# A graph network on one core: the first stage's VectorE steps take four groups in place of three, GpSimd takes two small operations and a table, and h gets four buffers

## The chip, the core and the metric

The kernel runs on one core of a Trainium2 chip. The metric is the device time of one execution in microseconds (us). A core has TensorE (PE in the profile, its weight loads PEld), VectorE (DVE), ScalarE (ACT), GpSimd (POOL) and SyncE (SP, which here only issues DMAs), each with its own stream of instructions; they meet through semaphores.

## What is computed

Two residual blocks of a graph network over 50,000 nodes of 128 features. Cut to what the changed stage serves:

```python
h = jnp.maximum(_layernorm(x), 0.0)            # pre-norm and relu
x = x + _L0_gnn_ref(h, ...)                    # its first act: layer_norm(h, ln1_g, ln1_b),
                                               # then attention over edges, skip, gate, MLP
h = jnp.maximum(_layernorm(x), 0.0)
x = x + _L1_gnn_ref(h, ...)                    # second graph layer
```

The first stage makes z, the two norms one after the other without g and b (these are folded into the weights): z = norm(relu(norm(x))). It also keeps a table of each row's first scale and offset (`stats`), from which a later stage makes h again.

## The kernel before

The program is a row of phases, with a barrier of all engines between them. The first phase is the one that is changed. It goes over the nodes in NGN = 49 groups of 1024 rows; a group is a tile of 128 partitions x G = 8 rows x 128 features (512 KB), and each engine treats it as 8 instructions of 128x128. Every engine runs its own software pipeline, written by the helper `pipeline(eng, n, depth, half, ways)`: in step s it does the parts of `half` for groups s, s-1, s-2 and so on, up to `depth` of them. There are 8 steps written out, then a loop of four steps a turn, then written-out steps again. Nothing else sets the order: each engine takes its instructions as they stand, and waits where a semaphore says so.

The parts of the first stage:

- SP (`nodes_a_sync`, lines 283 to 300, depth 5): in step s it loads x of group s into one of four buffers `xa`, once ScalarE has made h of group s-4 (`h_ready`); then it waits until z of group s-4 is whole (`za_ready` from ScalarE, `zd_ready` from VectorE) and stores it to `z_table`. So the load of group s+1 stands in SP's stream behind the store of group s-4.
- VectorE (`nodes_a_vector`, depth 3): for x of group s `bn_stats` x8 (L314), `bn_aggr` x8 (L319), minus the mean (`minus`, L324), variance plus eps (`var`, L325); for group s-2 the second offset (L332), the eighth row of z (L346), and a copy of scales and offsets into `stats` (L349); for h of group s-1 `bn_stats`, `bn_aggr`, the second variance (L328) and the first offset (L332).
- GpSimd (`nodes_a_gpsimd`, depth 2): two powers of -1/2 a group (L360).
- ScalarE (`nodes_a_scalar`, depth 2): in step s relu(x - mean) of group s, the tile `ha` with two buffers (8 instructions, L385), then rows 0 to 6 of z of group s-1 (7 instructions, L393), the tile `za` with two buffers.

After VectorE's last step of this pipeline the same phase prepares indices and weights (lines 463 to 546), and the barrier follows.

Of the kernel before, what the change touches and what calls it, by code (L numbers as in the profile page):

```python
# [29 lines left out]
ALU = mybir.AluOpType  # L30
ACT = mybir.ActivationFunctionType
AX = mybir.AxisListType

P = 128
D = 128
# [4 lines left out]
G = 8  # L40
# [8 lines left out]
EPS = 1e-5  # L49
# [66 lines left out]
def build(nc, x, src, dst, ea, ln1g, ln1b, wq, bq, wk, bk, wv, bv, we, wskip, bskip, wbeta,  # L116
          ln2g, ln2b, w1, b1, w2, b2, wl, bl, out):
    N, E = x.shape[0], src.shape[0]
    NGN = -(-N // GR)
# [31 lines left out]
    with ExitStack() as top:  # L151
        def sb(name, shape, dt=F32, ctx=top):
            return ctx.enter_context(nc.sbuf_tensor(name, shape, dt))
# [18 lines left out]
        held = sem("held")  # L172
# [9 lines left out]
        stats = sb("stats", [P, NGN, 4, G])  # L182
        stats2 = sb("stats2", [P, NGN, 2, G])
        deg = sb("deg", [P, HI])
        wq_t = sb("wq_t", [P, D])
# [16 lines left out]
        half_neg = sb("half_neg", [P, 512])  # L202
# [8 lines left out]
        with phase() as (ctx, t, s):  # L211
# [58 lines left out]
            var = t("vara", [P, 2, 2, G])  # L270
            norm = t("norma", [P, 4, 4, G])
            minus = t("minus", [P, 4, G])
            x_in, z_out = [s(f"xa_in{n}") for n in range(WAYS)], [s(f"za_out{n}") for n in range(2)]
            bn_done, aggr_done, var_ready, rstd_ready, norm_ready = (
                [s(f"a_{name}{n}") for n in range(2)] for name in ("bn_done", "aggr_done", "var_ready", "rstd_ready", "norm_ready"))
            minus_ready = s("a_minus_ready")
# [29 lines left out]
            def nodes_a_vector(dve):  # L306
                v = nc.vector

                def moments(g, slot, which, rows, ready):

                    par = slot % 2
                    for k in range(G):
                        ready(k)
                        last = v.bn_stats(six[:, which, par, k], rows[:, k])  # L314
                    last.then_inc(bn_done[which], 1)
                    dve.wait_ge(bn_done[which], g + 1)
                    hold(dve, held)
                    for k in range(G):
                        last = v.bn_aggr(mv[:, which, par, k], six[:, which, par, k])  # L319
                    last.then_inc(aggr_done[which], 1)  # L320
                    dve.wait_ge(aggr_done[which], g + 1)
                    at_least(dve, rstd_ready[which], g - 1)
                    if which == 0:
                        v.tensor_scalar(minus[:, slot], mv[:, 0, par, :, 0], -1.0, None, ALU.mult).then_inc(minus_ready, 1)  # L324
                        v.tensor_scalar(var[:, 0, par], mv[:, 0, par, :, 1], EPS, None, ALU.add).then_inc(var_ready[0], 1)  # L325
                    else:

                        v.scalar_tensor_tensor(var[:, 1, par], var[:, 0, par], EPS, mv[:, 1, par, :, 1], ALU.mult, ALU.add).then_inc(var_ready[1], 1)  # L328

                def offset(g, slot, which):  # L330
                    dve.wait_ge(rstd_ready[which], g + 1)
                    v.scalar_tensor_tensor(norm[:, slot, 2 * which + 1], mv[:, which, slot % 2, :, 0], -1.0,  # L332
                                           norm[:, slot, 2 * which], ALU.mult, ALU.mult).then_inc(norm_ready[which], 1)

                def half(new, mid, old):
                    if new:
                        g, slot, use = new
                        dve.wait_ge(x_in[slot], 16 * (use + 1))
                        moments(g, slot, 0, x_sb[:, slot], lambda k: None)
                    if old:  # L340
                        g, slot, use = old
                        offset(g, slot, 1)
                        dve.wait_ge(norm_ready[1], g + 1)
                        at_least(dve, z_out[slot % 2], 16 * (2 * use + slot // 2))
                        for k in range(ZA, G):
                            last = v.tensor_scalar(z_sb[:, slot % 2, k], h_sb[:, slot % 2, k], norm[:, slot, 2, k:k + 1],  # L346
                                                   norm[:, slot, 3, k:k + 1], ALU.mult, ALU.add)
                        last.then_inc(zd_ready, 1)
                        v.tensor_copy(stats[:, bass.ds(g, 1)].rearrange("p a b c -> p (a b) c"), norm[:, slot]).then_inc(stats_kept, 1)  # L349
                    if mid:  # L350
                        g, slot, use = mid
                        moments(g, slot, 1, h_sb[:, slot % 2], lambda k: dve.wait_ge(h_ready, 2 * g + k // 4 + 1) if k % 4 == 0 else None)
                        offset(g, slot, 0)
                pipeline(dve, NGN, 3, half, WAYS)

            def nodes_a_gpsimd(pool):
                def power(g, slot, which):
                    pool.wait_ge(var_ready[which], g + 1)
                    at_least(pool, stats_kept, g - 3)
                    nc.gpsimd.tensor_tensor(norm[:, slot, 2 * which], var[:, which, slot % 2], half_neg[:, 0:G], ALU.pow).then_inc(rstd_ready[which], 1)  # L360

                def half(new, mid):
                    if new:
                        power(new[0], new[1], 0)
                        if isinstance(new[0], int) and new[0] == 3:
# [7 lines left out]
                    if mid:  # L373
                        power(mid[0], mid[1], 1)
                pipeline(pool, NGN, 2, half, WAYS)

            def nodes_a_scalar(act):
                def half(mid, old):
                    if mid:
                        g, slot, use = mid  # L380
                        act.wait_ge(minus_ready, g + 1)
                        at_least(act, zd_ready, g - 1)
                        at_least(act, za_ready, g - 1)
                        for k in range(G):
                            last = nc.scalar.activation(h_sb[:, slot % 2, k], x_sb[:, slot, k], ACT.Relu, bias=minus[:, slot, k:k + 1])  # L385
                            if k % 4 == 3:
                                last.then_inc(h_ready, 1)
                    if old:
                        g, slot, use = old
                        act.wait_ge(norm_ready[1], g + 1)  # L390
                        at_least(act, z_out[slot % 2], 16 * (2 * use + slot // 2))
                        for k in range(ZA):
                            last = nc.scalar.activation(z_sb[:, slot % 2, k], h_sb[:, slot % 2, k], ACT.Identity, bias=norm[:, slot, 3, k:k + 1],  # L393
                                                        scale=norm[:, slot, 2, k:k + 1])
# [577 lines left out]
        with phase() as (ctx, t, s):  # L972
            ps = lambda name: ctx.enter_context(nc.psum_tensor(name, [P, 512], F32))
            WAYS = 4
# [210 lines left out]
            with block:  # L1185
# [176 lines left out]
                def _(dve):  # L1362
# [12 lines left out]
                    def half(load, fetch, prep, gating, mlp, ending, last):  # L1375
                        if fetch:
                            g, slot, use, ring, lap = fetch
                            at_least(dve, S["h_ready"], g - WAYS + 1)
                            v.tensor_copy(norm[:, ring], stats[:, bass.ds(g, 1), 0:2].rearrange("p a b c -> p (a b) c")).then_inc(S["tab_ready"], 1)
# [378 lines left out]
```

## Time and profile before

| | us |
|---|---|
| median of 3 runs (lowest to highest) | 3342.05 (3335.20 to 3350.62) |
| the profiled execution | 3360.67 |
| its span | 3359.0 |
| VectorE's last instruction of the first stage's pipeline begins at | 305.35 |
| first gather of the next phase begins at | 331.44 |

| window from the span's start | VectorE busy | ScalarE busy | GpSimd busy | DMA share |
|---|---|---|---|---|
| 60 to 285 us | 203.83 | 197.39 | 124.04 | 0.50 |
| 285 to 330 us | 36.95 | 19.77 | 9.97 | 0.27 |

The profiled execution is one of its own and 18.6 us above the median. A count behind an x in a row of the trace is of instructions that follow one another. What stands in brackets behind a row is how long the engine stood idle before it, and what ended that. VectorE's instructions overlap: the next starts before the last has ended, so steps are measured from start to start.

### The profile page before, as it was taken

How to read it: one execution, taken by the hardware profiler on the slowest of the kernel's cores; microseconds unless marked ns; L12 is line 12 of the kernel's file. 1: busy time of each engine (PE TensorE's matmuls, PEld its weight loads, DVE VectorE, ACT ScalarE, POOL GpSimd, SP SyncE). 2: the span in 40 equal slices, each digit the busy share in tenths (PEclk: the TensorE clock that was granted, in tenths of full speed). 3: DMA queues.
4: the chain of work that ended last, by engine and by line, in shares of the span. 5: the costliest groups of instructions: out<-in, count | busy, mean ns of one | idle time of the engine just before them, and what ended most of it. 6: DMA issues, size and time to landing. Idle time of an engine off the chain costs nothing. (4 is left out here: it accounts for less than half of the span.)

```text
span 3359.0 us, 56125 instructions
## 1 busy us (share of the span) xinstructions
PE 2214.6 (66%) x13730; PEld 1818.9 (54%) x13730; DVE 2175.1 (65%) x8781; ACT 1733.2 (52%) x4320; POOL 2336.3 (70%) x2233
## 2 busy tenths in 40 slices
PE   0001799999999898199999999983444443445454
PEld 0001788888888887066666666663333333434443
DVE  8998466666666666388888888861111114777777
ACT  7885344444444444189999899871111112333333
POOL 5553777777777775377777777737777765777776
PEclk9999899999999999599999999995555555555656
DMA  6444344454444554445555555525676763566676
GB/s 203 175 175 132 110 146 144 148 162 146 144 145 144 150 152 124 100 144 163 160 161 161 154 161 162 159 79 119 133 132 131 132 125 110 136 145 132 139 145 125
DMA packets 275065, 479.47 MB, mean 143 GB/s; under 512 B 58867, under 2 KB 167808, under 8 KB 274896
## 3 DMA queue, kind: packets, MB, share of 16 engines
q1 hardware_dynamic: 204838, 343.25, 33.4%
q0 software_dynamic: 63424, 133.57, 19.5%
q10 hardware_dynamic: 6682, 1.46, 0.2%
q14 instruction: 97, 0.79, 0.1%
q8 instruction: 24, 0.39, 0.1%
HBM read 293.32 MB, written 186.18 MB: 143 GB/s over the span
## 5 line engine op out<-in xcount | busy, mean ns | idle before, releaser
L1651 POOL DMA_INDIRECT aggc<-rows,node_row x392 | 424.3, 1082 | 122.4 <-issue 119.2
L1227 POOL DMA_INDIRECT agg<-rows,at_n x392 | 400.7, 1022 | 114.0 <-issue 113.5
L643 POOL DMA_INDIRECT zs<-z_table,src_col x392 | 375.5, 958 | 145.8 <-issue 138.1
L1490 POOL DMA_INDIRECT h2s<-h_table,src_col x392 | 371.7, 948 | 129.6 <-issue 106.7
L643 POOL DMA_INDIRECT zd<-z_table,dst_col x392 | 375.7, 958 | 119.5 <-issue 119.5
L1535 PE MATMUL p_sum<-h2s,same 128*128 128x129 f32 x784 | 207.1, 442 | 305.1 <-DMA h2s<-h_table,src_col 170.9
L1281 PE MATMUL p_f<-w_t,act 128*128 128x128 f32 x3136 | 376.2, 278 | 0.0
L1281 PEld LDWEIGHTS p_f<-w_t,act 128*128 128x128 f32 x3136 | 357.5, 192 | 22.2 <-issue 22.2
L1271 PE MATMUL p_f<-z_t,w_t 128*128 128x512 f32 x784 | 352.2, 602 | 14.9 <-ACT z_t L1319 13.6
L1535 PEld LDWEIGHTS p_sum<-h2s,same 128*128 128x128 f32 x784 | 176.4, 326 | 335.7 <-issue 251.3
L1522 DVE TENSOR_SCALAR same<-dst_sb,dst_g 128x128 f32<-128x128 uint16 x392 | 83.6, 303 | 399.0 <-DMA dst_sb<-dst 374.6
L1546 ACT ACTIVATE rows_sb<-p_sum 128x258 f32<-128x258 f32 x196 | 75.6, 386 | 428.1 <-PE p_sum L1535 416.3
L1323 ACT ACTIVATE act<-p_f,b_col 128x512 f32<-128x512 f32 x392 | 267.4, 682 | 25.4 <-PE p_f L1271 12.0
L1668 ACT ACTIVATE h2c<-x1c,normc 128x128 f32<-128x128 f32 x392 | 156.0, 480 | 239.3 <-DVE dinv_g L1708 210.5
L360 POOL TENSOR_TENSOR norma<-vara,half_neg 128x8 f32<-128x8 f32 x98 | 160.4, 1637 | 136.3 <-DVE vara L328 72.6
L1271 PEld LDWEIGHTS p_f<-z_t,w_t 128*128 128x128 f32 x784 | 146.2, 191 | 192.2 <-issue 163.9
L1688 PE MATMUL p_mt<-ident,mixed 128*128 128x128 f32 x392 | 88.5, 400 | 234.4 <-DVE mixed L1714 234.4
L813 ACT ACTIVATE v_sb<-p_v 128x264 f32<-128x264 f32 x196 | 76.5, 390 | 307.8 <-PE p_v L735 294.6
L1694 PE MATMUL p_w<-wl_t,m_t 128*128 128x128 f32 x784 | 180.4, 423 | 60.7 <-DVE total L1723 38.8
L885 DVE TENSOR_TENSOR q_sb<-p_qk,bq_row 128x256 f32<-128x256 f32 x196 | 82.5, 421 | 206.3 <-PE p_qk L728 202.4
L1694 PEld LDWEIGHTS p_w<-wl_t,m_t 128*128 128x128 f32 x784 | 168.8, 327 | 77.4 <-ACT m_t L1675 77.4
L556 PE MATMUL pset<-ident,srcf 98*128 98x98 f32 x4 | 1.6, 404 | 312.6 <-DVE dstf L467 308.9
(316 smaller groups left out, 6418.7 us busy)
## 6 DMA issues: line engine op xcount, KB each, us to landing
rows<-rows_sb SPq DMA_DIRECT2D x49, 576.0 KB, 3.8
skip_table<-skip_sb SPq DMA_DIRECT2D x49, 516.0 KB
skipb<-skip_table SPq DMA_DIRECT2D x49, 516.0 KB, 4.2
h_table<-h2b SPq DMA_DIRECT2D x49, 516.0 KB, 2.7
rows<-rows_sb SPq DMA_DIRECT2D x49, 516.0 KB
xa<-in_x_dram SPq DMA_DIRECT2D x49, 512.0 KB, 3.6
z_table<-za SPq DMA_DIRECT2D x49, 512.0 KB, 2.9
zn<-z_table SPq DMA_DIRECT2D x49, 512.0 KB
```

What stands on the lines that cost most here:

```text
L360: nc.gpsimd.tensor_tensor(norm[:, slot, 2 * which], var[:, which, slot % 2], half_neg[:, 0:G], ALU.pow).then_inc(rstd_ready[which], 1)
L643: pool.indirect_dma_start(out=to[:, slot, k], out_offset=None, in_=z_table, in_offset=bass.IndirectOffsetOnAxis(ap=col[:, g * G + k:g * G ...
L1227: pool.indirect_dma_start(out=agg[:, ring, k], out_offset=None, in_=rows0, in_offset=bass.IndirectOffsetOnAxis(ap=at_n[:, ring, k:k + 1], ...
L1271: t_.matmul(p_f1[c][:, :], w1_t[:, c * P:(c + 1) * P], z2_t[:, q].rearrange("p a b -> p (a b)"), start=True, stop=True).then_inc(S["f1_don ...
L1281: last = t_.matmul(p_f2[q][:, k * D:(k + 1) * D], act1[:, q, c, k * P:(k + 1) * P], w2_t[:, c], start=False, stop=(k == 3 and c == 3))
L1323: a.activation(act1[:, q, c], p_f1[c][:, :], ACT.Relu, bias=b1_col[:, c:c + 1]).then_inc(S["f1_copied"], 1)
L1490: pool.indirect_dma_start(out=h2s[:, slot, k], out_offset=None, in_=h2_table, in_offset=bass.IndirectOffsetOnAxis(ap=src_col[:, g * G + k: ...
L1535: last = nc.tensor.matmul(p_sum[u][:, j * ROW1:(j + 1) * ROW1], same[:, slot, 2 * u + j], h2s[:, slot, 2 * u + j], start=True, stop=True)
L1651: pool.indirect_dma_start(out=agg[:, slot, k], out_offset=None, in_=rows1, in_offset=bass.IndirectOffsetOnAxis(ap=node_row[:, g, k:k + 1], ...
L1668: last = a.activation(h2[:, slot % 2, k], x1_sb[:, slot, k], ACT.Relu, bias=norm[:, slot, 1, k:k + 1], scale=norm[:, slot, 0, k:k + 1])
L1688: last = t_.transpose(p_mt[q][:, k * P:(k + 1) * P], mixed[:, 4 * q + k], ident[:])
L1694: last = t_.matmul(p_w[q][:, k * D:(k + 1) * D], m_t[:, q, k], wl_t[:], start=True, stop=True)
```

## The change

VectorE's pipeline has depth 4. What it does in step s is now: `bn_stats` of x of group s (function `begin`); `bn_aggr` and the second variance of group s-2 (`finish`, "late"); `bn_aggr` and minus the mean of group s; second offset and eighth z row of group s-3; `bn_stats` of h of group s-1. The addition of eps to the first variance, the first offset and the copy into the table leave VectorE. GpSimd adds eps, takes the power straight into the table and multiplies it with `minus` there; of the late group it adds eps squared (VectorE's `var` leaves that out now) and takes the power. ScalarE makes h of group s and z of group s-3. `ha` has four buffers, the tables `stats` and `norma` two rows in place of four. SP's function isn't touched.

```diff
-            x_sb, h_sb, z_sb = t("xa", [P, WAYS, G, D]), t("ha", [P, 2, G, D]), t("za", [P, 2, G, D])
+            x_sb, h_sb, z_sb = t("xa", [P, WAYS, G, D]), t("ha", [P, WAYS, G, D]), t("za", [P, 2, G, D])
...
+                    if late:
+                        g, slot, use = late
+                        at_least(dve, norm_ready, g - 1)
+                        finish(g, slot, 1)
+                        at_least(dve, eps_added[1], g - 1)
+
+                        v.scalar_tensor_tensor(var[:, slot % 2], mv[:, 0, slot % 2, :, 1], EPS, mv[:, 1, slot % 2, :, 1],
+                                               ALU.mult, ALU.add).then_inc(var_ready, 1)
+                    if new:
+                        g, slot, use = new
+                        at_least(dve, eps_added[0], g - 1)
+                        at_least(dve, var_ready, g - 1)
+                        hold(dve, held)
+                        finish(g, slot, 0)
+                        at_least(dve, stats_kept, g - WAYS + 1)
+                        v.tensor_scalar(minus[:, slot], mv[:, 0, slot % 2, :, 0], -1.0, None, ALU.mult).then_inc(minus_ready, 1)
...
-                        v.tensor_copy(stats[:, bass.ds(g, 1)].rearrange("p a b c -> p (a b) c"), norm[:, slot]).then_inc(stats_kept, 1)
...
-                pipeline(dve, NGN, 3, half, WAYS)
+                pipeline(dve, NGN, 4, half, WAYS)
...
+                        nc.gpsimd.tensor_scalar(spread[:], mv[:, 0, slot % 2, :, 1], EPS, None, ALU.add).then_inc(eps_added[0], 1)
+                        pool.wait_ge(eps_added[0], g + 1)
+                        nc.gpsimd.tensor_tensor(kept[:, 0], spread[:], half_neg[:, 0:G], ALU.pow).then_inc(rstd_ready[0], 1)
+                        pool.wait_ge(rstd_ready[0], g + 1)
+                        pool.wait_ge(minus_ready, g + 1)
+                        nc.gpsimd.tensor_tensor(kept[:, 1], kept[:, 0], minus[:, slot], ALU.mult).then_inc(stats_kept, 1)
...
-                pipeline(act, NGN, 2, half, WAYS)
+                pipeline(act, NGN, 4, lambda new, mid, late, old: half(new, old), WAYS)
```

ScalarE at the start of the stage, before (`ha` is h, `za` is z):

```order
L385 ACTIVATE ha<-xa,minus 128x128 [waits a_minus_ready]
L385 ACTIVATE ha<-xa,minus 128x128 x7
L385 ACTIVATE ha<-xa,minus 128x128 [waits a_minus_ready]
L385 ACTIVATE ha<-xa,minus 128x128 x7
L393 ACTIVATE za<-ha,norma 128x128 [waits a_norm_ready1]
L393 ACTIVATE za<-ha,norma 128x128 x6
L385 ACTIVATE ha<-xa,minus 128x128 [waits a_za_ready,a_zd_ready,a_minus_ready]
```

And after:

```order
L401 ACTIVATE ha<-xa,minus 128x128 [waits a_minus_ready]
L401 ACTIVATE ha<-xa,minus 128x128 x7
L401 ACTIVATE ha<-xa,minus 128x128 [waits a_minus_ready]
L401 ACTIVATE ha<-xa,minus 128x128 x7
L401 ACTIVATE ha<-xa,minus 128x128 [waits a_minus_ready]
L401 ACTIVATE ha<-xa,minus 128x128 x7
L401 ACTIVATE ha<-xa,minus 128x128 [waits a_minus_ready]
L401 ACTIVATE ha<-xa,minus 128x128 x7
L409 ACTIVATE za<-ha,norma 128x128 [waits a_norm_ready]
L409 ACTIVATE za<-ha,norma 128x128 x6
```

The first z stood behind the second h; now it stands behind the fourth.

VectorE, from h of one group to x of the next, before (`six` holds the statistics of eight rows, `mva` mean and variance):

```order
L314 BN_STATS six<-ha 128x6 [waits a_h_ready]
L314 BN_STATS six<-ha 128x6 x3
L319 BN_AGGR mva<-six 128x2 [waits a_bn_done1]
L319 BN_AGGR mva<-six 128x2 x7
L328 SCALAR_TENSOR_TENSOR vara<-vara,mva 128x8 [waits a_rstd_ready1,a_aggr_done1]
L332 SCALAR_TENSOR_TENSOR norma<-mva,norma 128x8 [waits a_rstd_ready0]
L314 BN_STATS six<-xa 128x6 [waits xa_in1]
L314 BN_STATS six<-xa 128x6 x7
L319 BN_AGGR mva<-six 128x2 [waits a_bn_done0]
```

And after:

```order
L312 BN_STATS six<-ha 128x6 x3
L312 BN_STATS six<-xa 128x6 [waits xa_in1]
L312 BN_STATS six<-xa 128x6 x7
L319 BN_AGGR mva<-six 128x2 [waits a_norm_ready,a_bn_done1]
L319 BN_AGGR mva<-six 128x2 x7
L334 SCALAR_TENSOR_TENSOR vara<-mva 128x8 [waits a_eps_added1,a_aggr_done1]
L319 BN_AGGR mva<-six 128x2 [waits a_eps_added0,a_var_ready,a_bn_done0]
L319 BN_AGGR mva<-six 128x2 x7
L343 TENSOR_SCALAR minus<-mva 128x8 [waits a_stats_kept,a_aggr_done0]
L347 SCALAR_TENSOR_TENSOR norma<-mva,norma 128x8 [waits a_rstd_ready1]
```

The aggregation of h now stands between the statistics of the next x and their aggregation, ahead of `minus`.

SP, in both programs alike (`brow` and `wb` are small loads of weights):

```order
L300 DMA z_table<-za 128x1024 [waits a_za_ready,a_zd_ready]
L286 DMA xa<-in_x_dram 128x1024 [waits a_h_ready]
L289 DMA brow<-in_L_gnn_b_dram 128x128
L289 DMA brow<-in_L_gnn_W_b_dram 128x128
L289 DMA wb<-in_L_gnn_Wbeta_dram 128x384
L300 DMA z_table<-za 128x1024 [waits a_za_ready,a_zd_ready]
```

The store ahead is that of the first group, the load that of the sixth. Nothing moved here; what the store waits for is made in another step of ScalarE.

## Rows read from the trace of the kernel before

**Rows 1.** Busy time by stretch: us, then engines in order, clock, DMA share, GB/s.

```profile
60.00:285.00 225.00, 0.00 (x0) 0.00 (x0) 203.83 (x1470) 197.39 (x566) 124.04 (x76) 1.00 0.50 177
```

**Rows 2.** Waits from 60 to 285 us: total us, times, longest.

```profile
ACT za L393 <- DVE norma L332: 23.6, 38, 1.0
DVE mva L319 <- DVE six L314: 11.4, 73, 0.2
DVE six L314 <- issue: 2.3, 9, 0.3
```

**Rows 3.** Timeline of one step: start us, duration us, instruction, idle before.

```profile
161.31 1.64 DVE L314 BATCH_NORM_STATS2 six<-xa 128x6 f32<-128x128 f32 x8
...
161.56 0.35 SPq L300 DMA_DIRECT2D z_table<-za  x1
162.60 0.34 SPq L286 DMA_DIRECT2D xa<-in_x_dram  x1
163.11 0.64 DVE L319 BATCH_NORM_AGGREGATE mva<-six 128x2 f32<-128x6 f32 x8 [0.16 <-DVE six L314]
163.78 0.17 DVE L324 TENSOR_SCALAR minus<-mva 128x8 f32<-128x8 f32 x1
163.87 0.16 DVE L325 TENSOR_SCALAR vara<-mva 128x8 f32<-128x8 f32 x1
163.94 0.16 DVE L332 SCALAR_TENSOR_TENSOR norma<-mva,norma 128x8 f32<-128x8 f32 x1
164.19 1.64 POOL L360 TENSOR_TENSOR norma<-vara,half_neg 128x8 f32<-128x8 f32 x1 [1.15 <-DVE vara L325]
164.21 2.80 ACT L393 ACTIVATE za<-ha,norma 128x128 f32<-128x128 f32 x7 [0.41 <-DVE norma L332]
164.24 0.35 DVE L346 TENSOR_SCALAR za<-ha,norma 128x128 f32<-128x128 f32 x1
164.50 0.17 DVE L349 COPY stats<-norma 128x32 f32 x1
164.59 1.64 DVE L314 BATCH_NORM_STATS2 six<-ha 128x6 f32<-128x128 f32 x8
...
167.07 0.17 DVE L328 SCALAR_TENSOR_TENSOR vara<-vara,mva 128x8 f32<-128x8 f32 x1
167.12 2.44 ACT L385 ACTIVATE ha<-xa,minus 128x128 f32<-128x128 f32 x8
...
167.23 1.64 DVE L314 BATCH_NORM_STATS2 six<-xa 128x6 f32<-128x128 f32 x8
...
167.35 0.35 SPq L300 DMA_DIRECT2D z_table<-za  x1
168.07 0.34 SPq L286 DMA_DIRECT2D xa<-in_x_dram  x1
```

**Rows 4.** The tile `xa` from 60 to 285 us: its loads (first and last start) and their landing.

```profile
L286 SPq DMA_DIRECT2D xa<-in_x_dram x38: 337/338/343, 60.4 to 281.5; - x38
...
DMA to landing us min/median/max: 3.4/3.6/4.3
```

**Rows 5.** GpSimd's groups by form, whole span: count, busy us, mean ns, idle before.

```profile
L360 POOL TENSOR_TENSOR norma<-vara,half_neg 128x8 f32<-128x8 f32 x98 | 160.4, 1637 | 136.3 <-DVE vara L328 72.6 <-DVE vara L325 63.7
...
L1223 POOL COPY at_n<-node_row 128x8 int32 x36 | 6.5, 182 | 0.0
```

**Rows 6.** Timeline where two powers run back to back, and VectorE beside them.

```profile
31.20 3.28 POOL L360 TENSOR_TENSOR norma<-vara,half_neg 128x8 f32<-128x8 f32 x2
32.91 0.17 DVE L332 SCALAR_TENSOR_TENSOR norma<-mva,norma 128x8 f32<-128x8 f32 x1 [1.65 <-POOL norma L360]
...
33.38 0.17 DVE L349 COPY stats<-norma 128x32 f32<-128x32 f32 x1
```

**Rows 7.** Timeline: last x of the stage, and VectorE's last instruction of the pipeline.

```profile
292.39 1.64 DVE L314 BATCH_NORM_STATS2 six<-xa 128x6 f32<-128x128 f32 x8
...
305.35 0.18 DVE L349 COPY stats<-norma 128x32 f32<-128x32 f32 x1
```

More of the change, by code:

```diff
@@ L307, in nodes_a_vector, with begin, finish @@
                 v = nc.vector
-                def moments(g, slot, which, rows, ready):
-                    par = slot % 2
+                def begin(g, slot, which, rows, ready):
                     for k in range(G):
                         ready(k)
-                        last = v.bn_stats(six[:, which, par, k], rows[:, k])
+                        last = v.bn_stats(six[:, which, slot % 2, k], rows[:, k])
                     last.then_inc(bn_done[which], 1)
+                def finish(g, slot, which):
                     dve.wait_ge(bn_done[which], g + 1)
@@ L318, in moments, with half @@
                     for k in range(G):
-                        last = v.bn_aggr(mv[:, which, par, k], six[:, which, par, k])
+                        last = v.bn_aggr(mv[:, which, slot % 2, k], six[:, which, slot % 2, k])
                     last.then_inc(aggr_done[which], 1)
                     dve.wait_ge(aggr_done[which], g + 1)
[L322 to L335, printed above, removed]
+                def half(new, mid, late, old):
                     if new:
@@ L338, in half @@
                         dve.wait_ge(x_in[slot], 16 * (use + 1))
-                        moments(g, slot, 0, x_sb[:, slot], lambda k: None)
+                        begin(g, slot, 0, x_sb[:, slot], lambda k: None)
+                    if late:
[5 more added lines that the diff above has]
+                                               ALU.mult, ALU.add).then_inc(var_ready, 1)
@@ L343, in half @@
-                        dve.wait_ge(norm_ready[1], g + 1)
+                        dve.wait_ge(rstd_ready[1], g + 1)
+                        v.scalar_tensor_tensor(norm[:, slot, 1], mv[:, 1, slot % 2, :, 0], -1.0, norm[:, slot, 0],
+                                               ALU.mult, ALU.mult).then_inc(norm_ready, 1)
+                        dve.wait_ge(norm_ready, g + 1)
                         at_least(dve, z_out[slot % 2], 16 * (2 * use + slot // 2))
                         for k in range(ZA, G):
-                            last = v.tensor_scalar(z_sb[:, slot % 2, k], h_sb[:, slot % 2, k], norm[:, slot, 2, k:k + 1],
-                                                   norm[:, slot, 3, k:k + 1], ALU.mult, ALU.add)
+                            last = v.tensor_scalar(z_sb[:, slot % 2, k], h_sb[:, slot, k], norm[:, slot, 0, k:k + 1],
+                                                   norm[:, slot, 1, k:k + 1], ALU.mult, ALU.add)
@@ L348, in half @@
                         last.then_inc(zd_ready, 1)
-                        v.tensor_copy(stats[:, bass.ds(g, 1)].rearrange("p a b c -> p (a b) c"), norm[:, slot]).then_inc(stats_kept, 1)
                     if mid:
                         g, slot, use = mid
-                        moments(g, slot, 1, h_sb[:, slot % 2], lambda k: dve.wait_ge(h_ready, 2 * g + k // 4 + 1) if k % 4 == 0 else None)
-                        offset(g, slot, 0)
-                pipeline(dve, NGN, 3, half, WAYS)
+                        begin(g, slot, 1, h_sb[:, slot], lambda k: dve.wait_ge(h_ready, 2 * g + k // 4 + 1) if k % 4 == 0 else None)
@@ L356, in nodes_a_gpsimd, with half @@
+                pipeline(dve, NGN, 4, half, WAYS)
             def nodes_a_gpsimd(pool):
[L357 to L362, printed above, removed]
-                    if new:
-                        power(new[0], new[1], 0)
-                        if isinstance(new[0], int) and new[0] == 3:
+                def half(new, late):
+                    if new:
+                        g, slot, use = new
+                        kept = stats[:, bass.ds(g, 1)].rearrange("p a b c -> p (a b) c")
+                        pool.wait_ge(aggr_done[0], g + 1)
+                        hold(pool, held)
+                        nc.gpsimd.tensor_scalar(spread[:], mv[:, 0, slot % 2, :, 1], EPS, None, ALU.add).then_inc(eps_added[0], 1)
[4 more added lines that the diff above has]
+                        nc.gpsimd.tensor_tensor(kept[:, 1], kept[:, 0], minus[:, slot], ALU.mult).then_inc(stats_kept, 1)
+                        if isinstance(g, int) and g == 3:
@@ L372, in half @@
                             pool.dma_start(eaw[:], ea_pad.rearrange("(b r e) j -> r b (e j)", b=NB, r=RB)).then_inc(edges_in, 16)
-                    if mid:
-                        power(mid[0], mid[1], 1)
-                pipeline(pool, NGN, 2, half, WAYS)
+                    if late:
+                        g, slot, use = late
+                        pool.wait_ge(var_ready, g + 1)
+                        at_least(pool, rstd_ready[1], g)
+                        hold(pool, held)
+                        nc.gpsimd.tensor_scalar(var[:, slot % 2], var[:, slot % 2], EPS * EPS, None, ALU.add).then_inc(eps_added[1], 1)
+                        pool.wait_ge(eps_added[1], g + 1)
+                        at_least(pool, za_ready, g - WAYS + 1)
+                        at_least(pool, zd_ready, g - WAYS + 1)
+                        nc.gpsimd.tensor_tensor(norm[:, slot, 0], var[:, slot % 2], half_neg[:, 0:G], ALU.pow).then_inc(rstd_ready[1], 1)
+                pipeline(pool, NGN, 3, lambda new, mid, late: half(new, late), WAYS)
             def nodes_a_scalar(act):
-                def half(mid, old):
-                    if mid:
-                        g, slot, use = mid
+                def half(new, old):
+                    if new:
+                        g, slot, use = new
                         act.wait_ge(minus_ready, g + 1)
-                        at_least(act, zd_ready, g - 1)
-                        at_least(act, za_ready, g - 1)
+                        at_least(act, zd_ready, g - WAYS + 1)
+                        at_least(act, za_ready, g - WAYS + 1)
                         for k in range(G):
-                            last = nc.scalar.activation(h_sb[:, slot % 2, k], x_sb[:, slot, k], ACT.Relu, bias=minus[:, slot, k:k + 1])
+                            last = nc.scalar.activation(h_sb[:, slot, k], x_sb[:, slot, k], ACT.Relu, bias=minus[:, slot, k:k + 1])
                             if k % 4 == 3:
@@ L1378, in half @@
                             at_least(dve, S["h_ready"], g - WAYS + 1)
-                            v.tensor_copy(norm[:, ring], stats[:, bass.ds(g, 1), 0:2].rearrange("p a b c -> p (a b) c")).then_inc(S["tab_ready"], 1)
+                            v.tensor_copy(norm[:, ring], stats[:, bass.ds(g, 1)].rearrange("p a b c -> p (a b) c")).then_inc(S["tab_ready"], 1)
                         if ending:
```

21 lines of the change are left out of this document (10 added, 11 removed).

## The prediction

> **What bounds the stage now.** I read first the busy time by stretch, then the waits, then the timeline of one step. From 60 to 285 us VectorE is busy 203.8 of 225 us and ScalarE 197.4, the DMA engines half of the time [rows 1]. The waits say which of the two leads: ScalarE waits for VectorE 38 times, 23.6 us in all, while VectorE waits only for its own results, 11.4 us, and for its loop, 2.3 us [rows 2]. No wait for x is among VectorE's rows in this stretch. So VectorE bounds the stage. Loads of x start at 60.4 us and the last of 38 at 281.5 us [rows 4]: 221.1 / 37 = 5.97 us a step. The step shown takes 167.23 - 161.31 = 5.92 us [rows 3].
>
> **What the change takes off VectorE.** From start to start [rows 3]: eps 0.07 (163.87 to 163.94), the first offset 0.08 (the two operations between 167.07 and 167.23), the copy 0.09 (164.50 to 164.59): 0.24 us. Two waits of 0.16 us for its own `bn_stats` go, since 0.6 us or more of other work now lies between: 0.32. Against that, `bn_aggr` of x now waits until the late variance just ahead of it has landed: 0.17 us of that operation plus a few hundredths, where a start-to-start step is 0.08, so +0.12, and some more instructions that only wait, which I put at 0.05 to 0.1. VectorE's step falls from 5.97 to about 5.6. ScalarE needs 2.44 + 0.11 + 2.80 + 0.11 = 5.46 us (0.11 is the gap 167.01 to 167.12) and a little for its loop: about 5.6 too. By these two engines alone the stage would gain 0.37 x 48 = 18 us.
>
> **What the change does to the loads.** SP's stream stays: the load of group s+1 stands behind the store of group s-4, which waits for its z. Now ScalarE makes that z in its step s-3. After the change it makes z of group s-4 in step s-1, behind h of group s-1. So x of group s+1 is asked for only when ScalarE has finished its step s-1, and VectorE needs it at the start of step s+1. The fourfold `ha` lets z come later, and SP hands this delay on to x, whose own buffer has long been free. This closes a ring over two steps, and its length is a sum of rows. From the landing of x of group g:
> - `bn_stats` of x 1.60, late `bn_aggr` 0.67, late variance until landed 0.20, `bn_aggr` of x 0.67, and waiting instructions 0.15: 3.3 us until `minus` starts (163.11 to 163.78 is 0.67; 1.60 is 1.64 less some overlap) [rows 3];
> - from the start of a small VectorE result to ScalarE's start, as 163.94 to 164.21: 0.27;
> - h of group g 2.44, gap 0.11, z of group g-3 2.80: 5.35. VectorE's second offset is issued right behind `minus` and hidden by h;
> - from the end of z to SP's store: 167.01 to 167.35, 0.34;
> - from the store's issue to the load's: 0.72 in the later step, 1.04 in the one at the loop's edge [rows 3]; between them, nearer the lower, 0.83;
> - from issue to landing of x: 3.4 to 4.3, median 3.6, each with a store just ahead of it as here [rows 4].
>
> Together 3.3 + 0.27 + 5.35 + 0.34 + 0.83 + 3.6 = 13.7 us, and then it is x of group g+2 that has landed. Two such rings, odd and even groups, run beside each other; a step takes half, 6.85 us. That is longer than what VectorE or ScalarE need (5.6), so the ring decides, with or without the 0.4 us that VectorE gains. Its low end is 13.1 (3.1, 0.27, 5.3, 0.32, 0.72, 3.4), its high end 14.5 (landing 4.3 each time).
>
> **GpSimd.** It gets three small operations a group beside two powers of 1.64 us [rows 5]. None is in the trace; the nearest rows are a copy of the same size, 0.18 us, and the power itself, 1.64 us. I take 0.3, since only the power has a long inner computation: 3.28 + 0.9 + about 0.6 for waits on its own results = 4.8 us a step. The late power must be there a step after the aggregation that feeds it, 6.85 us later. Hidden. It would decide from (6.85 - 3.28 - 0.6) / 3 = 1.0 us each.
>
> **Contention.** A power starts at 164.19 in the step shown, and VectorE's eighth z row (0.35 us) and copy (0.17 us) run inside its 1.64 us [rows 3]. In [rows 6] two powers run from 31.20 to 34.48; a two-input operation of VectorE starts at 32.91 and a copy at 33.38, 0.17 us each, as everywhere else. No blocking is seen. [...]
>
> The new add and multiply aren't in the trace, so that VectorE is shut out stays as a rival below.
>
> [...]
>
> **The rest.** Nothing in the later phases changes but a copy out of the table with its source now contiguous; nothing is counted for it. The preparation that follows on VectorE and the barrier stand behind VectorE's last step, so a delay of the stage reaches the end in full.
>
> **The sum.** The first load that is chained is that of the sixth group; by the same rows, with one step of delay to fill the pipeline, it is used about where it is now, within 2 us; I take 1 us sooner. From there to x of the last group are 43 steps: now 43 x 5.96 = 256.3 us. After, 21 rings of 13.7 and one step of 5.6, as the two rings run close behind each other: 293.3. Plus 37.0. The drain from the last x to VectorE's end is 13.0 us now [rows 7]; it gets one more step without x, but with GpSimd in its way: late aggregation, powers 1.64 and their waits, final z: about 13.8. Plus 0.8. In all 37.0 - 1.0 + 0.8 = 37 us, against the profiled execution's own 3360.7: 3397.5. That is 1.1%. The profiled execution is 18.6 us above the median of 3342.05; against the median it is 3379.
>
> **The rivals.**
> - *The loads stay in time.* Then VectorE and ScalarE set 5.6 us and the time is 3342 - 18 = 3324. For it: no wait for x in 225 us now [rows 2]. Against it: the ring would have to be 11.2 us, which leaves landing 1.1 us, and no row of 38 is below 3.4. Chance 0.06.
> - *The ring is shorter than I add it up,* 11.6 to 12.7 us, because something in it overlaps that I put in a row; the gain and the wait nearly cancel, 3335 to 3358, about 3350. Chance 0.08.
> - *The ring decides.* 3379; by its ends, 21 rings of 13.1 or of 14.5 us, 3366 to 3396. Chance 0.77.
> - *VectorE is shut out by a GpSimd operation once a step,* for a power's length: its step is 5.6 + 1.64 = 7.2 us, longer than the ring; (7.2 - 5.97) x 48 = 59, so 3401. Against it [rows 6]. Chance 0.05.
> - *GpSimd becomes the bound.* If each small operation costs what a power does, its step is 3.28 + 4.92 + 0.6 = 8.8 us, and the time 3342 + 2.8 x 48 = 3478. It decides from 1.0 us each on. Against it: the copy at 0.18 us. Chance 0.04.
>
> That the change doesn't do what it says I don't count as a case of its own: the order of instructions shows it.
>
> **How the numbers follow.** The likeliest case gives 3379. The range takes in its ends, a few us of scatter between runs (the three lie 15 us apart) and the shut-out case: 3358 to 3402. It leaves out the two gain cases and the GpSimd bound, 0.18. A measurement of this kernel can tell about 0.5% from no change, 17 us. Faster by more than that is the first rival, 0.06. Within it is the second, 0.08. Slower is the rest, 0.77 + 0.05 + 0.04 = 0.86.
>
> **What would show it.** Between 60 and 300 us VectorE's `bn_stats` of x waits for the DMA of x in nearly every step, 1.0 to 1.5 us each, some 50 us in all; that row isn't there now. Loads of x start about 6.85 us apart. In the timeline each load follows at once behind the z store that ScalarE has just ended. ScalarE waits for `minus` 1.2 us or more a step. VectorE's busy time falls by some 8 to 15 us, its small operations keep 0.17 us, and GpSimd's step ends well before the next begins. I am wrong if the loads come 5.6 us apart (then landing or SP's order isn't as I read it), if the wait ahead of the second offset, for the late power, leads the list (then GpSimd decides), or if a VectorE operation beside GpSimd's takes 1 us or more.

## The result and the profile after

| | before | after |
|---|---|---|
| median of 35 runs each, us | 3340.68 (3331.51 to 3362.15) | 3358.51 (3351.90 to 3376.48) |
| profiled execution, us | 3360.67 | 3366.05 |
| first gather of the second phase (`zs`) starts at, us | 331.4 | 371.2 |
| gathers of the third phase (`agg`), first to last, us | 1396.0 to 2199.7: 803.7 | 1437.6 to 2225.6: 788.0 |
| VectorE busy, us | 2175.1 | 2164.9 |

The changed kernel is slower: ratio 1.0056, 95% interval 1.0045 to 1.0066, some 18 us. One execution of experiment 6, at 11491 us beside nine others of 3332 to 3355, is left out of its ratio. The forecast was 3379, 37 us slower. The first stage lost about what was forecast, and a later phase, of which the forecast said that it stays, gave 16 us back.

**The first stage.** The waits of the changed kernel from 60 to 285 us (total us, times, longest), which answer to [rows 2]:

```profile
POOL spread L367 <- DVE mva L319: 70.9, 33, 3.9
ACT ha L401 <- DVE minus L343: 58.2, 33, 3.5
DVE six L312 <- DMA xa<-in_x_dram: 39.0, 19, 2.9
DVE mva L319 <- DVE vara L334: 11.6, 33, 0.4
```

The third line is new: VectorE waits for the load of x. The first two only follow from it, since GpSimd and ScalarE wait for VectorE. The stretch's busy times, as [rows 1], and the loads of x, as [rows 4]:

```profile
60.00:285.00 225.00, 0.00 (x0) 0.00 (x0) 168.44 (x1188) 169.30 (x495) 132.68 (x165) 1.00 0.43 151
```

```profile
L286 SPq DMA_DIRECT2D xa<-in_x_dram x32: 337/338/352, 66.5 to 277.6; - x32
...
DMA to landing us min/median/max: 3.3/3.6/4.2
```

A load lands as fast as before, but the loads come (277.6 - 66.5) / 31 = 6.81 us apart in place of 5.97. VectorE and ScalarE are both busy for three quarters of the time: no engine bounds the stage any more. The timeline, as [rows 3], shows what does:

```profile
162.21 0.24 POOL L367 TENSOR_SCALAR spread<-mva 128x8 f32<-128x8 f32 x1 [0.76 <-DVE mva L319]
...
164.60 2.78 ACT L409 ACTIVATE za<-ha,norma 128x128 f32<-128x128 f32 x7
...
165.09 1.67 POOL L390 TENSOR_TENSOR norma<-vara,half_neg 128x8 f32<-128x8 f32 x1
166.61 1.65 DVE L312 BATCH_NORM_STATS2 six<-xa 128x6 f32<-128x128 f32 x8 [2.30 <-DMA xa<-in_x_dram]
167.72 0.35 SPq L300 DMA_DIRECT2D z_table<-za  x1
...
168.44 0.34 SPq L286 DMA_DIRECT2D xa<-in_x_dram  x1
...
170.10 0.17 DVE L343 TENSOR_SCALAR minus<-mva 128x8 f32<-128x8 f32 x1
170.20 0.17 DVE L347 SCALAR_TENSOR_TENSOR norma<-mva,norma 128x8 f32<-128x8 f32 x1
170.26 0.24 POOL L367 TENSOR_SCALAR spread<-mva 128x8 f32<-128x8 f32 x1 [3.50 <-DVE mva L319]
170.44 2.44 ACT L401 ACTIVATE ha<-xa,minus 128x128 f32<-128x128 f32 x8 [3.06 <-DVE minus L343]
170.52 0.34 DVE L352 TENSOR_SCALAR za<-ha,norma 128x128 f32<-128x128 f32 x1 [0.15 <-DVE norma L347]
170.69 1.70 POOL L369 TENSOR_TENSOR stats<-spread,half_neg 128x8 f32 x1 [0.19 <-POOL spread L367]
...
172.33 1.63 DVE L312 BATCH_NORM_STATS2 six<-xa 128x6 f32<-128x128 f32 x8
...
172.79 2.78 ACT L409 ACTIVATE za<-ha,norma 128x128 f32<-128x128 f32 x7
...
175.94 0.35 SPq L300 DMA_DIRECT2D z_table<-za  x1
...
176.76 0.34 SPq L286 DMA_DIRECT2D xa<-in_x_dram  x1
...
180.57 1.64 DVE L312 BATCH_NORM_STATS2 six<-xa 128x6 f32<-128x128 f32 x8 [2.59 <-DMA xa<-in_x_dram]
```

Follow the ring from 166.61: x has landed; `minus` 3.49 us later; ScalarE makes h, then z of an older group, which ends at 175.57; SP stores it at 175.94 and only then, at 176.76, asks for the next x but one, which lands 3.8 us later, at 180.57. That is 13.96 us for two steps. The x of the step between (172.33) belongs to the other ring and doesn't wait here; how the wait is shared between the two rings differs from execution to execution (experiment 9).

GpSimd's groups in the same stretch (count, busy us, mean ns, idle before), which answer to [rows 5]:

```profile
L369 POOL TENSOR_TENSOR stats<-spread,half_neg 128x8 f32 x33 | 55.3, 1676 | 6.0 <-POOL spread L367 6.0
L390 POOL TENSOR_TENSOR norma<-vara,half_neg 128x8 f32<-128x8 f32 x33 | 55.0, 1667 | 6.5 <-POOL vara L386 5.9
L386 POOL TENSOR_SCALAR vara<-vara 128x8 f32<-128x8 f32 x33 | 7.9, 241 | 2.8
...
L372 POOL TENSOR_TENSOR stats<-stats,minus 128x8 f32 x33 | 6.7, 203 | 6.1 <-POOL stats L369 6.1
```

The small operations cost 0.24 and 0.20 us. No engine other than GpSimd itself waits for any of them in this stretch.

**The stage's ends.** The sixth group's x, the last x, and VectorE's last instruction, as [rows 7]:

```profile
34.48 1.65 DVE L312 BATCH_NORM_STATS2 six<-xa 128x6 f32<-128x128 f32 x8 [0.85 <-DMA xa<-in_x_dram]
...
330.77 1.64 DVE L312 BATCH_NORM_STATS2 six<-xa 128x6 f32<-128x128 f32 x8 [2.52 <-DMA xa<-in_x_dram]
...
345.00 0.35 DVE L352 TENSOR_SCALAR za<-ha,norma 128x128 f32<-128x128 f32 x1 [0.87 <-DMA z_table<-za]
```

**The third phase.** VectorE's waits there, in the kernel before (1396 to 2226 us) and in the changed one (1437 to 2252 us):

```profile
DVE normb L1379 <- issue: 36.9, 8, 5.2
DVE x1b L1372 <- PE p_f L1281: 17.4, 18, 3.3
```

```profile
DVE x1b L1388 <- PE p_f L1297: 38.0, 48, 3.2
```

"issue" is time in which the engine waited for nothing that the profile shows. `normb` is the first instruction of VectorE's loop in this phase, four groups a turn; the stop is there once a turn. One of them, in the kernel before:

```profile
1696.68 0.69 DVE L1372 TENSOR_TENSOR x1b<-p_f,x_xl 128x512 f32<-128x512 f32 x1
1701.90 0.35 DVE L1379 COPY normb<-stats 128x16 f32 x1 [4.53 <-issue]
```

And the queue q14, of the kind `instruction` (packets, MB), from 1600 to 2226 us before and from 1640 to 2252 us after:

```profile
q14 instruction: 45, 0.37, 0.2%
```

```profile
q14 instruction: 5, 0.04, 0.0%
```

Forty packets fewer, five for each of eight turns. Three of the five come close to the stop; from 1697 to 1703 us, around the stop shown above, in the kernel before:

```profile
q14 instruction: 3, 0.02, 1.7%
```

That the engine stops there to fetch code is inferred from the two coming together: eight stops of 4.6 us in the mean and five packets a turn before, none of either in the changed kernel. There a turn of four groups takes 66.1 us in place of 68.0, and VectorE waits for TensorE instead (38.0 us in place of 17.4). Nothing in the source of this loop was changed, but for the shape of the table that it reads.

### The profile page after: what moved, and what is told of

Read it like the earlier page. It is cut to its first block and busy times, and to the rows that moved or that the text cites. A ratio compares the mean times of both kernels' runs of the same rounds, so it can differ in the third digit from the quotient of the medians.

```text
span 3364.3 us, 56412 instructions
## 1 busy us (share of the span) xinstructions
PE 2211.7 (66%) x13730; PEld 1819.4 (54%) x13730; DVE 2164.9 (64%) x8634; ACT 1728.7 (51%) x4320; POOL 2367.1 (70%) x2380
## 5 line engine op out<-in xcount | busy, mean ns | idle before, releaser
L1243 POOL DMA_INDIRECT agg<-rows,at_n x392 | 414.2, 1057 | 113.6 <-issue 113.1
L1667 POOL DMA_INDIRECT aggc<-rows,node_row x392 | 402.9, 1028 | 122.4 <-issue 119.2
L1287 PE MATMUL p_f<-z_t,w_t 128*128 128x512 f32 x784 | 351.4, 601 | 15.7 <-ACT z_t L1335 12.0
L1704 PEld LDWEIGHTS p_mt<-ident,mixed 128*128 128x128 f32 x392 | 71.2, 210 | 225.8 <-DVE mixed L1730 191.4
```

The lines of the kernel that those rows point to most:

```text
L1243: pool.indirect_dma_start(out=agg[:, ring, k], out_offset=None, in_=rows0, in_offset=bass.IndirectOffsetOnAxis(ap=at_n[:, ring, k:k + 1], ...
L1287: t_.matmul(p_f1[c][:, :], w1_t[:, c * P:(c + 1) * P], z2_t[:, q].rearrange("p a b -> p (a b)"), start=True, stop=True).then_inc(S["f1_don ...
L1667: pool.indirect_dma_start(out=agg[:, slot, k], out_offset=None, in_=rows1, in_offset=bass.IndirectOffsetOnAxis(ap=node_row[:, g, k:k + 1], ...
L1704: last = t_.transpose(p_mt[q][:, k * P:(k + 1) * P], mixed[:, 4 * q + k], ident[:])
```

## Experiments

Two theories for the first stage: the ring through SP's order (load of x behind the store of z, z behind h on ScalarE), or something in VectorE's and GpSimd's new work. Two for the third phase: the place of VectorE's code, or the table's new layout.

**1. The changed kernel, with the store one step later on SP.** Nothing but the place of the store against the load is altered.

```diff
-                pipeline(sp, NGN, 5, lambda load, a, b, c, old: half(load, old), WAYS)
+                pipeline(sp, NGN, 6, lambda load, a, b, c, d, old: half(load, old), WAYS)
```

> The changed kernel, SP's pipeline one deeper: in step s it stores z of group s-5, so a load of x stands behind a z that is one step older. Ring theory: a turn of about 13.8 us now spans three steps (4.6 us a step) and no longer decides; VectorE and ScalarE do, at 5.6 to 5.7 us. The wait for the load of x (39.0 us from 60 to 285 us in the changed kernel) goes, the stage shortens by 43 x 1.15 = 49 us against the changed kernel. Rival, GpSimd's chain or a shut-out of VectorE sets the step: it stays near 6.8 us and the wait only changes its name.

Measured: 3312.38 us against 3341.33, ratio 0.9908 (0.9895 to 0.9921). Its waits from 60 to 250 us:

```profile
POOL spread L367 <- DVE mva L319: 30.5, 34, 1.1
ACT ha L401 <- DVE minus L343: 14.9, 34, 0.7
DVE mva L319 <- DVE vara L334: 11.9, 34, 0.4
```

The wait for x is gone, loads come 5.59 us apart, and the first gather of the next phase starts at 313.2 us: 58 us earlier than in the changed kernel (49 was expected), 18 earlier than before. The ring is shown. And so is what the change is worth without it: of the 5.6 us that VectorE and ScalarE were said to need, 5.59 came. This version is faster than both kernels. Of its 29 us against before only the 18 us of the first stage are the change's own worth there; it also runs the third phase without stops (gathers over 786.9 us in place of 803.7).

**2. The kernel before, with the store two steps sooner.** The ring is made in a kernel that has none of the change.

```diff
-                pipeline(sp, NGN, 5, lambda load, a, b, c, old: half(load, old), WAYS)
+                pipeline(sp, NGN, 3, lambda load, a, old: half(load, old), WAYS)
```

> The kernel before, SP's pipeline of depth 3 in place of 5: it stores z of group s-2 ahead of the load of group s+1. Ring theory: a load then waits for z of group s-2, that ScalarE makes after VectorE's second offset in step s; from x to that offset 2.63 us, 0.27 to ScalarE, z 2.80, store 0.34, load 0.83, landing 3.6 = 10.5 us for ONE step in place of 5.97; about 47 x 4.5 = 210 us slower than before, and VectorE waits for the load of x some 4.5 us each step. Rival, the order of SP's stream doesn't matter since the loads' buffers are free: no change.

Measured: 3547.05 us, ratio 1.0626 (1.0611 to 1.0641), 206 us slower; 210 was worked out from the rows of the kernel before. In the timeline:

```profile
165.96 1.65 DVE L314 BATCH_NORM_STATS2 six<-xa 128x6 f32<-128x128 f32 x8 [4.32 <-DMA xa<-in_x_dram]
...
168.96 2.80 ACT L393 ACTIVATE za<-ha,norma 128x128 f32<-128x128 f32 x7 [5.02 <-DVE norma L332]
...
172.09 0.35 SPq L300 DMA_DIRECT2D z_table<-za  x1
...
172.93 0.34 SPq L286 DMA_DIRECT2D xa<-in_x_dram  x1
...
176.57 1.64 DVE L314 BATCH_NORM_STATS2 six<-xa 128x6 f32<-128x128 f32 x8 [4.50 <-DMA xa<-in_x_dram]
```

10.61 us from x to x, by the terms: 3.00 to z, 2.80, 0.33, 0.84, 3.64.

**3. The kernel before, with the store one step sooner** (depth 4). It tells a ring from a loss that grows with each step.

```diff
-                pipeline(sp, NGN, 5, lambda load, a, b, c, old: half(load, old), WAYS)
+                pipeline(sp, NGN, 4, lambda load, a, b, old: half(load, old), WAYS)
```

> The kernel before, SP's pipeline of depth 4 in place of 5: it stores z of group s-3 ahead of the load of group s+1. Ring theory: the same turn of about 10.5 us as with depth 3, now over two steps, 5.25 us each, less than VectorE's 5.97, so it doesn't decide: no wait for x of note, time within 5 us of before. Rival, what counts is how long ahead a load is issued, and the loss grows with each step that it comes nearer: a third to a half of the 206 us lost with depth 3.

Measured: 3343.36 us against 3334.86, ratio 1.0032 (1.0019 to 1.0045), 8 us where 5 was the limit. But the stage isn't where they are: VectorE waits for no x from 60 to 285 us, and the first gather starts at 331.8 us, as before. The ring of 10.6 us (measured in experiment 2) over two steps is shorter than two steps of VectorE, 2 x 5.97 = 11.9 us, and costs the stage nothing. In its profile the first gather of the last phase starts at 2793.7 us, against 2796.6 in the kernel before, so no phase ahead of it is slower there; where the 8 us of the medians lie stays open.

**4. The changed kernel, 40 memsets longer on VectorE.** They run from 1.12 to 2.14 us, while it waits for the first x, which it starts on at 4.16 us (at 4.21 in the changed kernel). By the count behind this experiment the third phase's loop (301 instructions) then starts as many instructions from the program's beginning as in the kernel before, 1588 in place of 1548. That count leaves out branches and the instructions that do nothing but wait for a semaphore. With them the loop is 349 long and starts after 1781 instructions before, 1752 after the change and 1792 here; experiments 10 to 12 come back to this.

```diff
                     v.memset(zrow[:], 0.0).then_inc(pads_set, 1)
+                    for n in range(40):
+                        v.memset(spare[:, n:n + 1], 0.0)
```

> The changed kernel with 40 one-element memsets on VectorE while it waits for the first x: its program ahead of the third phase's loop is then as long as in the kernel before. Theory of code loading: the stops of 4.4 to 4.7 us at VectorE's first instruction after the loop's jump in the third phase (8 of them, 36.9 us, in the kernel before, none in the changed one), and the 40 more packets of the instruction queue there, hang on where the code stands; they come back, and the third phase is 16 us longer: 3374 us. Rival, they come from something else in the change (the table's layout, which the first instruction after the jump reads, or memory addresses): nothing comes back, 3358 us. The stage itself keeps 6.8 us a step.

Measured: 3362.52 us, ratio 1.0073 (1.0061 to 1.0085). The stops are back, and so are the packets:

```profile
DVE normb L1398 <- issue: 28.7, 8, 4.7
```

```profile
q14 instruction: 97, 0.79, 0.1%
```

So the stops hang on where the code stands. Their price didn't come as expected: they last 3.6 us in the mean in place of 4.6, the gathers span 793.0 us, 5 more than in the changed kernel and not 16, and the median is 3363 where 3374 was expected.

**5. The kernel before, 88 memsets longer.** The table's layout is the old one. By the first count the loop then starts after 1588 + 88 = 1676 instructions, 128 more than in the changed kernel (1548). That a shift by 128 keeps the kind was an assumption here; experiments 6 and 7 measured it.

```diff
                     v.memset(zrow[:], 0.0).then_inc(pads_set, 1)
+                    for n in range(88):
+                        v.memset(spare[:, n:n + 1], 0.0)
```

> The kernel before with 88 one-element memsets on VectorE at its start: 40 instructions short of 128 more. [...]

Measured: 3323.85 us, ratio 0.9945 (0.9932 to 0.9958). Its instruction queue over the whole span and its gathers of the third phase:

```profile
q14 instruction: 58, 0.48, 0.0%
```

```profile
L1230 POOL DMA_INDIRECT agg<-rows,at_n x392: 943/947/1992, 1397.2 to 2184.8; - x196
```

No stops, gathers over 787.6 us in place of 803.7, and 17.5 us off the whole kernel, by instructions that do nothing. The table's layout is out as a cause: it is the old one here.

**6 and 7. A shift by 128 instructions of both kernels.** The same loop of memsets with 128.

```diff
                     v.memset(zrow[:], 0.0).then_inc(pads_set, 1)
+                    for n in range(128):
+                        v.memset(spare[:, n:n + 1], 0.0)
```

> [...] Theory, the stops depend on where the loop stands within packets: as in the kernel before, 8 stops of some 4.5 us, 97 packets in the instruction queue, time within 3 us of before (3338 to 3345). Rival, any shift of the code takes the stops away, or 88 instructions did it by another period: no stops, 57 packets, about 3324 us.

> The changed kernel with 128 memsets in the same place. Theory of the place within packets: no stops, 57 packets, as in the changed kernel, third phase's gathers span 788 us, time 3356 to 3362. Rival, a shift by another length brings them back: stops of 3 to 4.7 us, 97 packets, gathers over 793 us or more.

Measured: the kernel before keeps its 8 stops (36.4 us) and 98 packets at 3335.66 us against 3334.86, ratio 1.0008 (0.9989 to 1.0026); the changed one stays without stops, 59 packets, gathers over 787.4 us, 3359.02 us, ratio 1.0084 (1.0067 to 1.0101). Not every shift matters; one by 128 doesn't. That 128 instructions fill whole packets was assumed; what is measured is that this shift keeps the kind in both kernels.

**8. Both causes at once:** the changed kernel with SP's depth 6 and the 40 memsets.

```diff
-                pipeline(sp, NGN, 5, lambda load, a, b, c, old: half(load, old), WAYS)
+                pipeline(sp, NGN, 6, lambda load, a, b, c, d, old: half(load, old), WAYS)
...
                     v.memset(zrow[:], 0.0).then_inc(pads_set, 1)
+                    for n in range(40):
+                        v.memset(spare[:, n:n + 1], 0.0)
```

> The changed kernel with SP's pipeline of depth 6 and the 40 memsets: both causes at once. If the two are separate, the first stage is as short as with the deeper store alone (first gather of the second phase at 313 us), the stops are back (8, 97 packets) and the third phase's gathers span 793 us (as with 40 memsets before) to 803 (as in the kernel before): 5 to 16 us more than 3312, 3317 to 3328. If the stops hung on how long the first stage takes, they stay away: 3312.

Measured: 3313.08 us against 3339.90, ratio 0.9931 (0.9908 to 0.9955). The first gather is at 312.2 us, the stops are back (26.6 us, 8), the gathers span 790.7 us against 786.9 without the memsets. The two causes are separate in the trace. The price was expected too high again: the median lies below the 3317 to 3328 named, and 4 us for the short stops is too little to be seen in it.

**9. The changed kernel again,** unaltered, beside the same runs of before as experiment 8.

> The changed kernel itself, unaltered, beside the same runs of before. Sum from the traces: first gather 39.8 us later, third phase's gathers 15.9 us shorter, so +24 us; the 35 runs said +17.8. If the sum holds on this chip too, 0.7% slower; if the rest of 6 us is real, 0.5 to 0.6%.

Measured: 3361.13 us against 3339.90, ratio 1.0069 (1.0044 to 1.0094), 21 us; both readings lie in the interval. (The gathers of the first pair of profiles differ by 803.7 - 788.0 = 15.7 us, not 15.9.) The profile of this run is a second one of the same kernel, and shows how far a single profile can be trusted. Its wait for x from 60 to 285 us:

```profile
DVE six L312 <- DMA xa<-in_x_dram: 38.8, 33, 2.1
```

The total is that of the first profile, but here every one of 33 steps waits, 1.2 us in the mean. The first gather of the second phase starts at 368.4 us, 37.0 later than before in place of 39.8, and the `agg` gathers span 787.8 us: 37.0 - 15.9 = 21 us, which is what this run measured.

**10 to 12. Where the stops are.** The changed kernel with 20, 62 and 84 memsets, one execution each.

```diff
                     v.memset(zrow[:], 0.0).then_inc(pads_set, 1)
+                    for n in range(20):
+                        v.memset(spare[:, n:n + 1], 0.0)
```

> The changed kernel with 20 memsets. The third phase's loop on VectorE is 301 instructions long. [...] By my count of the program the loop starts at 12 (changed kernel, no stops) or 52 (with 40 memsets, stops) past a multiple of 128. [...]

> The changed kernel with 62 memsets: place 74 of 128. [...]

> The changed kernel with 84 memsets: place 96 of 128, 44 past the place that has stops. [...]

Measured, in this order, the waits at the loop's first instruction:

```profile
DVE normb L1398 <- issue: 34.2, 8, 4.8
```

```profile
DVE normb L1398 <- issue: 27.0, 8, 3.5
```

```profile
DVE normb L1398 <- issue: 27.5, 8, 4.1
```

All three have stops and 97 or 98 packets, with gathers over 805.6, 793.9 and 792.0 us; the single times are 3376.13, 3368.18 and 3364.07 us, against 3339.78 for the kernel before. By the first count the places 32, 52, 74 and 96 of 128 all stop, and 12, the changed kernel's, doesn't. But that count was wrong, as said under 4. With every instruction of VectorE's program counted as one place, in the order of the place within 128 (a shift by 128 kept the kind in experiments 6 and 7; the place of the changed kernel with 40 memsets is called 0, so only the distances tell):

| kernel | VectorE instructions ahead of the loop | place in 128 | stops, mean |
|---|---|---|---|
| changed, 40 memsets | 1792 | 0 | 3.6 us |
| changed, 62 | 1814 | 22 | 3.4 us |
| changed, 84 | 1836 | 44 | 3.4 us |
| before, 88 | 1869 | 77 | none |
| changed; with 128 | 1752; 1880 | 88 | none |
| changed, 20 | 1772 | 108 | 4.3 us |
| before; with 128 | 1781; 1909 | 117 | 4.6 us |

By the first count the kernel before and the changed one with 40 memsets stood at one place, with stops of two lengths; by this one each kind has its own stretch of places: the short stops at 0 to 44, none at 77 and 88, the long ones at 108 and 117. No run was made to find an end of the free stretch, and none shows why it is free.

There are two lengths of stop: the long one (4.3 to 4.6 us each, 16 to 18 us in all) in the kernel before and with 20 memsets, the short one (3.3 to 3.6 us, 4 to 6 us in all) at the others. That the short one costs a third and not three quarters comes out of VectorE's waits for TensorE at `x1b`. Over the whole program these are 48.9 us in the changed kernel, which has no stops, and 28.6 before, 28.2 with 40 memsets, 26.5 with 62 and 26.9 with 84: some 20 to 22 us of stops replace a wait that is there anyway, and only the rest is paid, 36.9 - 20.3 = 16.6 us before (15.7 by the gathers) and 27.0 - 22.4 = 4.6 us with 62 (5.9 by the gathers). With 20 and with 40 memsets the two ways agree within 4 us only.

| run | first gather, us | `agg` gathers span, us | stops | median, us |
|---|---|---|---|---|
| before | 331.4 | 803.7 | 8, 36.9 us | 3340.68 |
| changed | 371.2 | 788.0 | none | 3358.51 |
| changed, store later (1) | 313.2 | 786.9 | none | 3312.38 |
| changed, 40 memsets (4) | 367.2 | 793.0 | 8, 28.7 us | 3362.52 |
| before, 88 memsets (5) | 330.1 | 787.6 | none | 3323.85 |

## Why the prediction was wrong, point by point

- *The order on SP closes a ring over x, h and z:* right. 13.7 us was forecast for a turn, 13.96 is the turn shown, and 2 x 6.81 = 13.6 the mean; experiment 1 unmakes it and experiment 2 makes it.
- *Its terms:* `minus` 3.3 us after x, measured 3.49; landing 3.6, median 3.6. In VectorE's part the wait for its own late variance was costed too low: 0.33 to 0.42 us idle are seen where 0.12 with the waiting instructions of 0.05 to 0.1 was added. ScalarE's gap between h and z went the other way: za starts as h ends, within 0.1 us.
- *43 steps, 293.3 us:* 330.77 - 34.48 = 296.3, and 293.5 in the second profile (experiment 9). *Start 1 us sooner:* 1.6. *Drain 13.8:* 14.2 from start to start (345.00 - 330.77, as 13.0 was before), as the last z rows now wait for a store (0.87 us), which the forecast hadn't seen. The stage's delay of 37 us is 39.8 by the first gather, and 37.0 in the second profile.
- *The waits:* "in nearly every step, 1.0 to 1.5 us each" is what the second profile shows, 33 of 33 steps at 1.2 us; in the first, 19 steps wait and up to 2.9 us each. Both have 39 us from 60 to 285 us, and 41 to 42 up to 300, where "some 50 us in all" was forecast: that total was too high.
- *GpSimd hidden:* right; from 162.21 to 166.76 its five operations take 4.55 us, forecast 4.8. *No shut-out:* right; the offset with two SBUF inputs at 170.20 takes 0.17 us and the eighth z row at 170.52 takes 0.34 us, each with a GpSimd operation starting inside it; over the 33 steps from 60 to 285 us their means are 0.161 and 0.346 us, as before (0.159 and 0.346). The upper end of the range, 3402, took in a VectorE stopped for a power's length (1.64 us) once a step. No run shows that: in the nine profiles of the changed first stage none of the stage's VectorE instructions takes more than 0.4 us.
- ***"Nothing in the later phases changes [...]; nothing is counted for it":*** this is the step that failed. The forecast put this term at nothing without having looked. The third phase became 15.7 us shorter. The change took 29 instructions out of VectorE's program ahead of that phase's loop (11 more that only wait, 40 fewer of the others), and moved the loop to a place where its jump back brings no stop and no packets (before: 8 stops of 4.6 us, five packets each). Experiments 4 and 5 put the stops in and take them out by memsets alone. The sign was in the trace of before: 36.9 us of "issue" at `normb`. I had read the waits of the first stage only.
- *The sum:* 39.8 - 15.7 = 24 us by the first pair of profiles, 37.0 - 15.9 = 21 with the second profile of the changed kernel; 17.8 by 35 runs and 21 by experiment 9. So 3 of the 6 us are the scatter of single profiles, and the other 3 aren't explained. The last phase can't be used to look for it in single traces: its gathers (`aggc`) take from 513 to 542 us from first to last in the runs shown here, and the kernel before had the longest of them in its profile, 542.4.

So the likeliest case was the right one in the stage, the total fell between it and no change, and the size of the loss was overstated by a factor of two.

## What to carry to other kernels

When a result is made a step later, look at what stands behind its store in the queue that issues the loads: here SP's queue, in program order, turned a delayed store into a delayed load, 6.81 us apart in place of 5.97, although the buffer that is loaded had long been free. Add up the ring from landing to landing and divide by the steps that it spans; one step more between store and load here was worth 1.4% of the changed kernel. And before saying that other phases stay as they are, look for "issue" ahead of the first instruction of each loop: here such stops, 26.6 to 36.9 us in all, came and went with the length of the program ahead of the loop, and the 16 us that they cost the kernel before are nearly as much as the 18 by which the changed kernel is slower. When you count that program, count the instructions that only wait too.

## What the runs showed of the hardware

A jump back in a loop of 349 VectorE instructions stopped the engine for 3.3 to 4.6 us in the mean, with five packets of about 8 KB on the instruction queue each time (0.37 MB / 45), or not at all, with none. Which of them depends on where the loop stands: a shift by 128 instructions keeps the kind in both kernels, shifts by 20, 40, 62 and 84 of the changed kernel bring the stops, and one by 88 takes them from the kernel before. Why one kind of stop lasts 1 us longer stays open; it costs three times as much mainly because a large part of either kind only replaces waits for TensorE: at `x1b` VectorE waits 26.5 to 31.4 us in all in every kernel with stops, and 47.7 to 51.6 us in every kernel without.

Of TensorE's clock nothing hangs here: it has no work in the first stage (0.00 us busy from 60 to 285 us), and the granted clock in the third phase is 0.97 of full speed in both kernels (1396 to 2200 us before, 1437 to 2226 us after).
